# Context attention with head width eight: bf16 part stacks per pair of heads instead of masked f32 query copies

### What does this kernel compute?

```python
# L2_xattn; L1_xattn is the same with scores / sqrt(8), and its weights zeroed for masked query rows
qh = (q @ wq + bq).reshape(b, -1, 16, 8).transpose(0, 2, 1, 3)      # (4, 16, 512, 8)
kh = (k @ wk + bk).reshape(b, -1, 16, 8).transpose(0, 2, 1, 3)      # (4, 16,  77, 8)
vh = (v @ wv + bv).reshape(b, -1, 16, 8).transpose(0, 2, 1, 3)
scores = jax.nn.softmax(jnp.einsum('bhqd,bhkd->bhqk', qh, kh), axis=-1)
attn = jnp.einsum('bhqk,bhkd->bhqd', scores, vh)
return attn.transpose(0, 2, 1, 3).reshape(b, -1, 128) @ wo + bo
```

### What does the change do?

Queries and keys of a context attention are split in three bf16 parts each, on VectorE (queries) and GpSimd (keys), repeated to six slots on ScalarE and GpSimd, and laid out by eight DMAs for the keys and eight for the queries, so that the 16 rows x 8 slots of a pair of heads become 128 partitions. The two spare slots hold 0 in `QS` and, in `KS`, 1 for the rows of the head itself and 0 for the other's; the keys of the second head of a pair stand beside those of the first with the other head's rows at zero. The four masked copies `qG` are gone. A score unit of four heads is two bf16 matmuls of 154 columns instead of one f32 matmul of 308. The maxima are split and turned in two halves of eight heads and go by DMA to rows of the spare slots, so that the second scores are one bf16 matmul of 512 columns for a head, instead of an f32 one and a bf16 one. Score units go round over three banks instead of four; the planned start of the scores moves from 6 to 10.

```diff
+CONTEXT_GROUPS = ((0, 2), (2, 4), (4, 6), (6, 8))
...
+    c["paritycol"] = np.tile(np.kron(np.eye(2, dtype=np.float32), np.ones((HD8, 1), np.float32)), (8, 1))
...
+    PAIRS, U = H // 2, 4 * TJ
     x_ready, xT_ready, mask_ready = s.x_ready, s.xT_ready, s.mask_ready
-    units = [(j, q) for j in range(TJ) for q in (0, 2, 1, 3)]
-    D1, D2 = 0.6, 1.7
-    T1 = 6.0
+    units = [(j, 2 * hf + q) for hf in range(2) for j in range(TJ) for q in range(2)]
+    D1, D2 = 0.6, 0.85
+    T1 = 10.0
...
+    T2 = T1 + D1 * U + 1.0
+    for n in range(H):
+        plan += [(T2 + D2 * n, "st", n), (T2 + D2 * n + 0.7, "exp", n)]
+    for u in range(G):
+        at = T2 + D2 * (4 * u + 3) + 1.5
+        plan += [(at, "pv", u), (at + 0.8, "gather", u), (at + 1.4, "out", u), (at + 2.0, "att", u)]
...
-    qG = s.tile("qG8", [P, 4, T])
-    bqG = s.tile("bqG8", [P, 4])
-    keys = s.tile("keys8", [P, 4, nk])
+    keys = s.tile("keys8", [P, 2, nk])
+    keys_left = s.tile("keysleft8", [P, 2, nk])
+    key_parts = s.tile("keyparts8", [P, SLOTS, 2, nk], BF16)
+    left = s.tile("left8", [P, T])
+    parts = s.tile("parts8", [P, SLOTS, T], BF16)
+    QS = s.tile("QS8", [P, PAIRS, T], BF16)
+    KS = s.tile("KS8", [P, PAIRS, 2, nk], BF16)
     mx = s.tile("mx8", [P, TJ, H])
     part = s.tile("part8", [P, TJ, H], BF16)
-    nm = s.tile("nm8", [P, TJ, 4, 32])
-    nmT = s.tile("nmT8", [P, T], BF16)
+    nm = s.tile("nm8", [P, 2, TJ, 2, 4, H // 4])
+    nmT = s.tile("nmT8", [2 * H, 2, T], BF16)
...
-        return bank[u % 4][:, 0:4 * nk]
+        return bank[u % 3][:, 0:4 * nk]
...
-        pe.wait_ge(*q_ready(5))
-        pe.wait_ge(*keys_ready(1))
         pe.wait_ge(*v_ready(1))
+        pe.wait_ge(*queries_split(2))
+        pe.wait_ge(*keys_loaded(16 * PAIRS))
         for t, kind, u in plan:
             yield t
             if kind == "score":
                 j, q = units[u]
-                if u >= 4:
-                    pe.wait_ge(*scores_read(u // 2 * 2 - 2))
-                pe.matmul(score_bank(u), qG[half(q // 2), q, j * P:(j + 1) * P], keys[half(q // 2)].rearrange("p h n -> p (h n)"),
-                          start=True, stop=True, tile_position=(64 * (q // 2), 0)).then_inc(scores_ready.sem, 1)
+                for loaded, (first, last) in zip(pairs_loaded, CONTEXT_GROUPS):
+                    if j == 0 and 2 * q == first:
+                        pe.wait_ge(*loaded(16 * (last - first)))
+                if u >= 3:
+                    pe.wait_ge(*scores_read(u - 2))
+                for i in range(2):
+                    mm = pe.matmul(score_bank(u)[:, 2 * i * nk:2 * (i + 1) * nk], QS[:, 2 * q + i, j * P:(j + 1) * P],
+                                   KS[:, 2 * q + i].rearrange("p o n -> p (o n)"), start=True, stop=True)
+                mm.then_inc(scores_ready.sem, 1)
...
             elif kind == "st":
                 if u == 0:
-                    pe.wait_ge(*max_copied(1))
-                else:
-                    pe.wait_ge(*exp_done(2 * u))
-                for o in range(2):
-                    pe.matmul(bank[o][0:nk, :], keys[half(o), u // 2, :], qG[half(o), u % 2 + 2 * o, :], start=True, stop=False,
-                              tile_position=(64 * o, 0))
-                for o in range(2):
-                    pe.matmul(bank[o][0:nk, :], s.w["selhead"][half(o), u % 2 + 2 * o, u // 2, :], nmT[half(o), :], start=False, stop=True,
-                              tile_position=(64 * o, 0)).then_inc(st_ready.sem, 1)
+                    pe.wait_ge(*first_rows(16))
+                    pe.wait_ge(*scores_read(U))
+                if u == H // 2:
+                    pe.wait_ge(*last_rows(16))
+                if u >= 2:
+                    pe.wait_ge(*exp_done(u - 1))
+                pe.matmul(bank[u % 2][0:nk, :], KS[:, u // 2, u % 2, :], QS[:, u // 2, :], start=True, stop=True).then_inc(st_ready.sem, 1)
...
+    def sync(sp):
+        yield T1 - 5
+        sp.wait_ge(*keys_pads(1))
+        sp.wait_ge(*keys_split(4))
+        sp.wait_ge(*keys_repeated(2))
+        for i in range(PAIRS):
+            sp.dma_start(KS[:, i], key_parts[2 * HD8 * i:2 * HD8 * (i + 1)]).then_inc(keys_loaded.sem, 16)
+        yield T1 - 2
+        sp.wait_ge(*queries_pads(1))
+        sp.wait_ge(*queries_split(4))
+        sp.wait_ge(*queries_repeated(2))
+        for loaded, (first, last) in zip(pairs_loaded, CONTEXT_GROUPS):
+            for i in range(first, last):
+                sp.dma_start(QS[:, i, :], parts[2 * HD8 * i:2 * HD8 * (i + 1)]).then_inc(loaded.sem, 16)
+        for t, kind, u in plan:
+            yield t
+            if kind == "spread":
+                sp.wait_ge(*max_copied(u + 1))
+                sp.dma_start(QS[FILLED::MAX_STEP, 4 * u:4 * u + 4, :], nmT[:, u, :]).then_inc((first_rows, last_rows)[u].sem, 16)
...
+    def gpsimd(g):
+        own = s.w["paritycol"][:].unsqueeze(2).to_broadcast([P, 2, nk])
+        yield 0
+        g.wait_ge(*xT_ready)
+        for n in range(FILLED, SLOTS):
+            ins = g.tensor_copy(key_parts[:, n], own)
+        ins.then_inc(keys_pads.sem, 1)
+        g.memset(parts[:, FILLED:SLOTS, :], 0.0).then_inc(queries_pads.sem, 1)
+        g.memset(nm[:], 0.0).then_inc(rows_pads.sem, 1)
+        yield 2
+        first, second, third = (key_parts[:, n] for n in FIRST_SLOT["k"])
+        g.wait_ge(*keys_apart(1))
+        g.tensor_copy(first, keys[:]).then_inc(keys_split.sem, 1)
+        g.wait_ge(*keys_split(1))
+        g.tensor_tensor(keys_left[:], keys[:], first, ALU.subtract).then_inc(keys_split.sem, 1)
+        to = key_parts[:, MORE_SLOTS["k"][0]]
+        g.tensor_copy(to, first.unsqueeze(1).to_broadcast(to.shape)).then_inc(keys_repeated.sem, 1)
+        g.wait_ge(*keys_split(2))
+        g.tensor_copy(second, keys_left[:]).then_inc(keys_split.sem, 1)
+        g.wait_ge(*keys_split(3))
+        g.tensor_tensor(third, keys_left[:], second, ALU.subtract).then_inc(keys_split.sem, 1)
+        g.tensor_copy(key_parts[:, MORE_SLOTS["k"][1]], second.unsqueeze(1)).then_inc(keys_repeated.sem, 1)
...
-        a.wait_ge(*projected(2))
-        a.wait_ge(*q_ready(1))
-        for q in range(4):
-            a.activation(qG[:, q, :], bank[0][:], ACT.Identity, bias=bqG[:, q:q + 1], scale=s.w["quadcol"][:, q:q + 1]).then_inc(q_ready.sem, 1)
+        for n in range(2):
+            yield T1 - 6 + 1.5 * n
+            a.wait_ge(*queries_split(2 * n + 1))
+            to = parts[:, MORE_SLOTS["q"][n], :]
+            a.copy(to, parts[:, FIRST_SLOT["q"][n]:FIRST_SLOT["q"][n] + 1, :].to_broadcast(to.shape)).then_inc(queries_repeated.sem, 1)
...
-                if u >= 4:
-                    a.wait_ge(*pv_done(u // 2 - 1))
-                for o in range(2):
-                    n = 2 * u + o
-                    a.wait_ge(*st_ready(n + 1))
-                    a.activation(PT[0:nk, n // 4 % 2, n % 4, :], bank[o][0:nk, :], ACT.Exp, scale=scale).then_inc(exp_done.sem, 1)
+                if u >= 8:
+                    a.wait_ge(*pv_done(u // 4 - 1))
+                a.wait_ge(*st_ready(u + 1))
+                a.activation(PT[0:nk, u // 4 % 2, u % 4, :], bank[u % 2][0:nk, :], ACT.Exp, scale=scale).then_inc(exp_done.sem, 1)
...
-        v.tensor_scalar(bqG[:], s.w["quadcol"][:], bq, None, ALU.mult).then_inc(q_ready.sem, 1)
-        link(v.memset(nm[:], 0.0))
         v.wait_ge(*projected(1))
-        v.scalar_tensor_tensor(keys[:], bank[1][:, 0:nk].unsqueeze(1).to_broadcast([P, 4, nk]), bk,
-                               s.w["headcol4"][:].unsqueeze(2).to_broadcast([P, 4, nk]), ALU.add, ALU.mult).then_inc(keys_ready.sem, 1)
+        v.scalar_tensor_tensor(keys[:], bank[1][:, 0:nk].unsqueeze(1).to_broadcast([P, 2, nk]), bk,
+                               s.w["paritycol"][:].unsqueeze(2).to_broadcast([P, 2, nk]), ALU.add, ALU.mult).then_inc(keys_apart.sem, 1)
+        yield 2
+        v.wait_ge(*projected(2))
+        v.tensor_scalar(first, bank[0][:], bq, None, ALU.add).then_inc(queries_split.sem, 1)
+        v.wait_ge(*queries_split(1))
+        v.scalar_tensor_tensor(left[:], bank[0][:], bq, first, ALU.add, ALU.subtract).then_inc(queries_split.sem, 1)
+        v.wait_ge(*queries_split(2))
+        v.tensor_copy(second, left[:]).then_inc(queries_split.sem, 1)
+        v.wait_ge(*queries_split(3))
+        v.tensor_tensor(third, left[:], second, ALU.subtract).then_inc(queries_split.sem, 1)
...
-                v.wait_ge(*scores_read(len(units)))
-                link(v.tensor_scalar(mx[:], mx[:], -1.0, None, ALU.mult))
+                by_parity = lambda t_: t_.rearrange("p j (g o) -> p j o g", o=2)
+                v.wait_ge(*scores_read(U // 2 * (u + 1)))
+                v.wait_ge(*rows_pads(1))
+                heads = slice(H // 2 * u, H // 2 * (u + 1))
+                m, m16 = mx[:, :, heads], part[:, :, heads]
+                link(v.tensor_scalar(m, m, -1.0, None, ALU.mult))
                 for w in range(3):
-                    link(v.tensor_copy(part[:], mx[:]))
```

(85 more changed lines are left out.)

10 lines of the change are left out of this document (6 added, 4 removed).

### What does the profiler show before the change?

The page is one execution under the profiler, slowest core; times in us unless marked ns, Lnnn a source line. Parts: engine busy times, 40 slices in busy tenths (PEclk is TensorE's granted clock), DMA queues, the critical chain, the costliest instruction groups (busy, mean ns, idle before and its releaser), DMA issues.

```text
span 3111.5 us, 38689 instructions
## 1 busy us (share of the span) xinstructions
PE 2550.3 (82%) x13120; PEld 1322.1 (42%) x13201; DVE 1773.7 (57%) x4879; ACT 1298.5 (42%) x3060; POOL 679.2 (22%) x917
## 2 busy tenths in 40 slices
PE   4788897799987887878658988977999888878865
PEld 2333335334543585234323333443345446743343
DVE  5544437635564597744566534485256547887164
ACT  1555621443324442563425555215432344335741
POOL 1420002411101484100123100014201126830000
PEclk7899898879887998999869999997798789989986
DMA  5100002200000002200121000022001000021000
GB/s 179 30 1 1 1 1 53 54 2 21 24 24 0 1 1 55 56 1 31 29 56 18 1 1 1 1 53 55 1 21 35 14 1 1 28 55 29 1 1 7
DMA packets 43591, 73.35 MB, mean 24 GB/s; under 512 B 4417, under 2 KB 36225, under 8 KB 41602
## 3 DMA queue, kind: packets, MB, share of 16 engines
q1 hardware_dynamic: 42818, 69.59, 9.4%
q10 hardware_dynamic: 576, 1.29, 0.1%
HBM read 43.86 MB, written 1.05 MB: 14 GB/s over the span
## 4 chain that ended last, share of the span: by engine, by line
PE 58%; DVE 20%; ACT 9%; issue 7%; POOL 2%; DMA 1%; SPq 1%; another core or an unknown queue 0%; ACTq 0%; DVEq 0%; POOLq 0%
PE psum L565 4%; PE psum L994 4%; PE psum L555 3%; DVE floor_s L2266 3%; PE psum L2167 3%; PE psum L1005 3%; ACT PT_s L1026 3%; DVE mx_s L707 2%; PE psum L1542 2%; PE psum L1359 2%; PE psum L1372 2%; PE psum L743 2%; PE psum L818 2%; PE psum L1834 2%; PE psum L972 2%
## 5 line engine op out<-in xcount | busy, mean ns | idle before, releaser
L634 ACT ACTIVATE PT_s<-psum 128x512 f32<-128x512 f32 (+3 forms) x768 | 343.0, 498 | 249.3 <-PE psum L555 233.8
L386 POOL TENSOR_SCALAR ve<-mv 128x4 f32<-128x4 f32 x48 | 13.4, 279 | 1563.4 <-DVE mv L376 1563.2
L538 PE MATMUL psum<-KS_s,QS_s 128*128 128x512 bf16 (+3 forms) x730 | 227.5, 364 | 108.0 <-DMA KS_s<-parts_s 43.8
L2193 POOL TENSOR_TENSOR buffer<-sim_s 128x1024 f32<-128x1024 f32 x128 | 270.7, 2130 | 156.6 <-DVE floor_s L2266 87.0
L704 DVE CUSTOM_DVE_ANT_0 rest_s<-psum,packed_early 128x128 f32<-128x128 f32 (+3 forms) x512 | 224.3, 487 | 58.3 <-PE psum L538 56.6
L555 PE MATMUL psum<-QS_s,KS_s 128*128 128x512 bf16 (+3 forms) x725 | 223.4, 354 | 32.0 <-ACT PT_s L634 15.5
L565 PE MATMUL psum<-PT_s,vaug 128*9 128x512 f32 (+3 forms) x1536 | 174.3, 528 | 67.6 <-POOL PT_s L677 53.4
L677 POOL TENSOR_SCALAR_AFFINE_SELECT PT_s<-PT_s 128x128 f32<-128x128 f32 x512 | 147.3, 298 | 358.8 <-ACT PT_s L634 354.0
L2226 ACT ACTIVATE above_s<-buffer,below_s 128x1024 f32<-128x1024 f32 x128 | 145.4, 1149 | 129.5 <-PE psum L2167 80.0
L1044 ACT ACTIVATE PT_s<-psum 128x512 f32<-128x512 f32 (+1 forms) x224 | 121.1, 592 | 162.8 <-PE psum L996 162.8
L2167 PE MATMUL psum<-packed_early,above_s 128*128 128x128 f32 x1024 | 142.9, 285 | 50.5 <-DVE floor_s L2266 44.4
(11 more groups left out here) (449 smaller groups left out, 5069.3 us busy)
## 6 DMA issues: line engine op xcount, KB each, us to landing
buffer<-packed_experts SPq DMA_DIRECT2D x36, 384.0 KB, 3.5
QS_s<-parts_s SPq DMA_DIRECT2D x96, 128.0 KB
KS_s<-parts_s SPq DMA_DIRECT2D x192, 64.0 KB
buffer<-packed_moe SPq DMA_DIRECT2D x4, 2048.0 KB, 8.1
buffer<-packed_cross SPq DMA_DIRECT2D x4, 2048.0 KB, 7.6
buffer<-packed_product SPq DMA_DIRECT2D x4, 1024.0 KB, 5.0
packed_early<-packed_early SPq DMA_DIRECT2D x1, 2654.0 KB
raw_s<-packed_setup SPq DMA_DIRECT2D x1, 1840.0 KB, 7.0
```

The lines of the kernel that those rows point to most:

```text
L538: pe.matmul(bank[n % 4][:, 0:n_keys], QS[:, h // 2, j * P:(j + 1) * P], KS[:, h % 2, h // 2, 0:n_keys], start=True, stop=True).then_inc(ri ...
L634: a.activation(PT[:, u // 4 % 2, i, q0_of(c):T], bank[u % 3][:, q0_of(c):T], ACT.Exp, scale=scale).then_inc(exp_done.sem, 1)
L2193: g.tensor_tensor(fs[:, n % 2], m[:, 0, :].unsqueeze(2).to_broadcast([P, NK, NK]), m[:, 1, :].unsqueeze(1).to_broadcast([P, NK, NK]), ALU. ...
```

### How fast was the old version?

| what | value |
|---|---|
| time, median of 3 (lowest, highest) | 3131.95 us (3117.47, 3134.06) |
| span of the profiled execution | 3111.5 us |
| PE busy | 2550.3 us, 82% of the span |
| DVE busy | 1773.7 us, 57% |
| ACT busy | 1298.5 us, 42% |
| POOL busy | 679.2 us, 22% |
| chain that ended last | PE 58%, DVE 20%, ACT 9%, issue 7%, POOL 2% |
| of it, scores of the context attentions (L1359, L1372) | 2% and 2% |
| mean granted TensorE clock | 0.879 |

### What was expected?

The prediction took TensorE as the bound where the change acts. It summed 110 us saved, less 20 for the layer 2 overlap and 35 for waits and VectorE, to 55 us less: 3077 us, range 3030 to 3118.

### Did it help?

New time over old: 0.9846, so faster.

The kernel after took 3078.64 us, median of four runs (3075.9 to 3081.7), against 3133.01 us (3117.47 to 3135.41, four runs) for the kernel before. The recorded ratio is 0.9846, 95% interval 0.982 to 0.9872; the two medians alone would give 0.9827. Timed again beside the experiments, the same kernel came to 3083.88 us against 3121.67 us, a ratio of 0.9879 (0.9857 to 0.9902). By the two ratios it is 1.2 to 1.5% faster, some 38 to 48 us. The profiled spans differ by 37.3 us, 3111.5 against 3074.2.

What follows compares the result with a forecast made beforehand.

Steps and rivals of the forecast that it cites:

- TensorE relieved of some 110 us: Context attention scores: 188 us of TensorE work replaced by bf16 matmuls of 40 us (second scores) and 38 us (first).
- Most of it is on the path: Most of the TensorE saving shortens the time, as the exponentials waited 77.5 us for exactly these score matmuls.
- First scores: First scores, 84.7 us of TensorE in f32, become 256 bf16 matmuls of 154 columns, 0.15 us each, 38 us.
- 40 us for layout waits, part of it covered: Layout DMAs of eight attentions, two trips each (parts, maxima rows): 40 us of new waits, partly covered by the other stream.
- the 35 us that I took for waits and VectorE together: Charge against the TensorE saving, over all context attentions: 35 us for layout waits and added VectorE work together.
- About 20 us for the splits on VectorE: Query splits: four VectorE passes of 0.6 to 0.7 us, about 20 us over all, less bias and mask steps' cost.
- 20 us less for the overlap with a stage bound by VectorE in layer 2: Layer 2, around 1080 us: waits go through the other stream's VectorE feed-forward passes, so 20 us of TensorE saving is discounted.

Runs made afterwards that it cites:

- two issuing engines: Kernel after with key and query transfers issued in turn, but ScalarE issues the first four query pairs and SyncE the rest: 3064.41 us, ratio 0.9841 to the kernel before.

### Why was the prediction right, and where its terms were not?

The forecast was 3077 us, 1.8% down, and the kernel took 3078.64 us, 1.5% down by the ratio (1.2% in a second comparison). Direction and total hold; that they agree within 2 us is luck, as the terms below show.

The main cause of the gain: with short bf16 matmuls, and with a wait for one PSUM bank at a time, the second scores of one head are computed while ScalarE works out the exponentials of the head before. In all eight attentions the part from the second scores on became shorter, 197.0 us instead of 233.2 in sum, while the part before it, with cheaper first scores but the new layout work, grew a little, from 252.9 to 257.7 us. Making TensorE wait for both exponentials of a pair again, as the old code did, with every matmul still bf16, brought the time from 0.9879 back to 0.9976 of the kernel before (interval 0.9952 to 1.0) and the later parts to 223.8 us. The cheaper first scores are needed as well, to pay for the layout in front of them. The forecast's path to the total, term by term:

- **TensorE relieved of some 110 us.** The kind was right, the size too large. The score groups lost 93.3 us (187.9 to 94.6), since a matmul of 512 columns took 0.40 us of busy time and not 0.31, and one of 154 columns 0.17 and not 0.15. The 0.31 us was the mean of a group of the self-attentions that mixes widths from 128 to 512 columns; its 512-column matmuls alone, 346 recorded ones of 131.6 us, give 0.38. TensorE as a whole lost 85.8 us, between two profiles that lack the same number of matmul records.
- **"Most of it is on the path", because the exponentials waited for these matmuls.** The wait did fall, from 77.5 to 24.6 us. But I read it as time of matmul work, and it was as much a matter of order: both exponentials of a pair had to end before the next pair's matmuls began. Issuing each new second-score matmul twice added 20 us of TensorE work and hardly moved the time (0.9887 beside 0.9879). The alternation of banks in the old kernel alone gave only 0.9978; its f32 and maxima matmuls take 0.92 us a head against 0.59 for an exponential. A gain from shorter matmuls and from another wait together cannot be read off either one's duration.
- **First scores.** Here matmul time does count: issued twice, they cost about 17 us for 27 us more of TensorE work, and in f32 again, with their query copies and with the layout work kept, the whole gain was lost (1.0009). The part of the first attention up to the second scores shrank from 41.2 to 29.6 us.
- **40 us for layout waits, part of it covered.** The waits were 47.9 us for parts and 1.3 us for the rows of the maxima. With score matmuls that read a constant instead, and the waits put at the end, the kernel was 0.5 to 0.8% faster than the changed kernel: 15 to 25 us is what they really cost, within the 35 us that I took for waits and VectorE together. Part of it was avoidable: eight key transfers, 0.65 us each, were issued ahead of the first query transfer. Issuing keys and queries in turn, with each wait for its own pairs, took the time from 0.9879 to 0.9831.
- **About 20 us for the splits on VectorE.** VectorE's busy time rose by 31 us, and GpSimd's by 30 us, for its work on the keys and the spare slots, which the sum had no term for.
- **20 us less for the overlap with a stage bound by VectorE in layer 2.** This term was too small. The change in layer 1 alone gives 0.9884, all of the gain; in layer 2 alone it makes the kernel slower, 1.0041 (1.0022 to 1.0059). By the timelines layer 2 lost 3.2 us in the first half of the span and 5.9 in the second: its first phases were short before (33.4 and 21.7 us), and the splits and the layout lengthened both by 5 us, more than the second phases gave back in 2.8 and 4.3 us. The chain of waits shows what came in: in each of these two attentions about 4 us of GpSimd's key work, 6.7 us of issues on SyncE and 3.4 us of landing stand on it, none of which the chain before had. The reason that I gave, VectorE passes of the other stream around 1080 us, does not fit: the context attentions of that half end at 1041.8 us, and inside them TensorE had the largest share of the chain, 43 of 63 and 32 of 49 us, VectorE under 7 us each.

So the terms erred in both directions. TensorE's relief was put some 20 us too high and the discount for layer 2 was too small; against that stand the waits, which cost 15 to 25 us where 35 were charged for them and VectorE, and the overlap of matmul and exponential, which the sum did not have. What VectorE's added passes cost was not timed apart.

Part of layer 1's gain may hang on the clock. In the first attention before the change, the granted clock was 0.56 from the keys to the second scores, where TensorE was busy 38.77 of 41.20 us; after it, 0.72 over 29.60 us. The windows of both kernels for this stretch, each with PE, PEld, DVE, ACT and POOL busy, then the clock, the DMA share and GB/s:

```profile
636.60:677.80 41.20, 38.77 (x115) 13.36 (x115) 14.31 (x47) 14.25 (x29) 6.43 (x22) 0.56 0.00 2
```

```profile
635.40:665.00 29.60, 20.53 (x119) 7.85 (x117) 15.75 (x53) 12.90 (x29) 9.23 (x31) 0.72 0.26 49
```

So much of this stretch was at the lower of the two levels, 1.2 GHz, before the change. In the other three first phases the clock went the other way, 1.00, 0.69 and 1.00 before and 0.89, 0.63 and 0.81 after. It is not the f32 matmuls as such that bring it down: with the first scores back in f32 in the changed kernel, the first attention's clock was 0.82. How much of the gain is the clock's was not tried apart.

### What carries over to other kernels?

When an engine waits for another, ask whether it waits for the length of the work or for its turn. Here a wait for a whole pair made two engines take turns although the work had become short, and freeing banks one by one gave no clear gain while the producer was slower than the consumer. A layout by many small transfers should be issued in the order in which it is read, with the first consumer waiting for its own pieces alone. And a change made at several places should be timed at each: here layer 1 carried the gain and layer 2 was better left as it was; the better issue order was timed only with both changed.

### What did the runs show of the hardware?

In two of the first four attentions, a wait for the layout was followed by a lower clock that the kernel before did not have there, and the other stream's matmuls were slowed too. In the second attention TensorE idled 4.19 us before the first scores; the window behind it ran at a clock of 0.50:

```profile
738.00:744.00 6.00, 5.55 (x17) 2.79 (x18) 2.02 (x5) 0.60 (x1) 0.00 (x0) 0.50 0.80 183
```

A pair of the other stream's f32 matmuls took 1.02 us before this wait and 2.00 us behind it:

```profile
730.38 1.02 PE L1888 MATMUL psum<-xT,buffer 128*128 128x512 f32 x2
...
738.59 2.00 PE L1888 MATMUL psum<-xT,buffer 128*128 128x512 f32 x2
```

In the kernel before the same phase had a clock of 1.00 throughout. So had it with the better issue order, where TensorE idled 0.98 us before its first scores there:

```profile
725.40:753.70 28.30, 24.71 (x134) 15.06 (x133) 23.96 (x64) 6.21 (x10) 2.51 (x8) 1.00 0.47 93
```

The fourth attention repeats this, with 5.25 us idle and then 0.50 over 9 us. The third does not show it: there TensorE idled 5.55 us and the clock was 0.50 behind it, but it was 0.50 in that phase of the kernel before as well, which had no such wait. The two lines are the kernel after and the kernel before:

```profile
881.00:906.00 25.00, 19.26 (x76) 12.12 (x76) 11.06 (x32) 1.32 (x3) 2.52 (x2) 0.50 0.25 69
```

```profile
908.00:930.00 22.00, 20.18 (x64) 11.81 (x62) 8.97 (x26) 2.98 (x7) 3.57 (x2) 0.50 0.13 48
```

The matmul of 154 bf16 columns shows the level in its own durations, minimum, median and maximum in ns: 227/309/335 in the kernel after and 227/232/335 with two issuing engines. The Trainium skill, page "TensorE: Matmul & The Clock Gate", section "Single matmul latency", gives a latency for each level that makes 311 ns at 1.2 GHz and 230 ns at 2.4 GHz for 154 columns, by my estimate from its formulas; the trace agrees, with 309 and 227. So in the kernel after most first scores ran at the lower level, and with two issuing engines most ran at the full one.

SyncE needs about 0.65 us from one issue of a transfer to the next, whether of 38.5 or 128 KB, and a query transfer landed 3.1 us after its issue. Sixteen of them in a row are over 10 us of an attention of 50 to 66. The Trainium skill, page "DMA: Bandwidth & Descriptors", section "Issuing engines are not separate DMA queues", says that initiating from several engines saves only the issuing time on the sequencer. The two-engine run agrees so far as it goes: TensorE's recorded waits for the layout fell from 47.9 to 19.3 us, and the time did not fall below that of the version with the better order on one engine, 0.9841 against 0.9831.
